# A transformer block: prologue split by batch, mask as a stacked row, scores and maxima tiles as 32-column matmuls

### Which function is being tuned?

```python
x = x + xattn(layernorm(x), ctx, ctx, mask)   # x 2x256x256, ctx 2x4096x256, 16 heads of 16
x = x + retention(layernorm(x))               # 4 heads, keys of 64, values of 128, rotary, gated
x = x + experts(layernorm(x))                 # 8 experts of 256x256, softmax gate, weights under 0.1 dropped

def xattn(query, key, value, mask):
    q, k, v = heads(query @ w_q.T + b_q), heads(key @ w_k.T + b_k), heads(value @ w_v.T + b_v)
    scores = where(mask, -inf, einsum('bhqd,bhkd->bhqk', q, k) / 4)   # mask 256x4096, True hides
    return merge(einsum('bhqk,bhkd->bhqd', softmax(scores), v)) @ w_o.T + b_o
```

### Which lines change?

The mask of the first key block is no longer added by matmuls with an identity. One row of it becomes a 97th row of the key stack, against ones in the query stack, and the maxima follow it as rows 98 to 100; a new term of the run-time test asks that this row holds for all queries. x is loaded, normalized, transposed and projected by batch; GpSimd cuts three of the four query groups and the second key group. The first warm-up has 12 matmuls and not 34, and those between the tiles are gone; half keys, queries, values and the counting of the mask stand there. The maxima of the first two groups are turned by matmuls straight onto partitions 96 to 99, and ScalarE copies them into the stack without a DMA. Each score or tile matmul of 128 output rows becomes four of 32 stationary columns. Near the end the layer norm, transposes and first projection of batch 0 stand earlier, and some matmuls of the tail change places. Cut to its core:

```diff
...
-WARM_UP, KEEP_WARM = 34, 3
-ODD_LATE, ODD_EARLY, ODD_AT = 256, 200, 7
+WARM_UP = 12
...
-            out.append((m - FIRST_TILES) // 2)
+            out.append((m - FIRST_TILES) * 2 // 3)
...
-ROWS_AT = {LAST_TILE[st] + 2: st for st in range(1, STAGES)}
+ROWS_AT = {LAST_TILE[st] + (2 if st > 1 else 1): st for st in range(1, STAGES)}
...
-LATER = {5: ("k", 3), 11: ("v", 0), 18: ("v", 1)}
+LATER = {10: ("k", 3), 12: ("v", 0), 18: ("v", 1)}
...
+            def load_x(b, loaded):
+                tiles = slice(QT * b, QT * b + QT)
+                sp.dma_start(x_in[:, tiles, :], a["x"][b * NQ:(b + 1) * NQ, :].rearrange("(t p) c -> p t c", p=P)).then_inc(loaded, 16)
+            load_x(0, s["x_loaded"])
...
+            load_x(1, s["x_second"])
             sp.dma_start(wv[:, :, :], a["wv"].rearrange("(c p) n -> p c n", p=P)).then_inc(s["wv_loaded"], 16)
-            sp.wait_ge(s["const_ready"], 1)
-            sp.dma_start(kstack[MROW:KROWS, :, :, :].rearrange("r b h k -> r (b h k)").rearrange("r (n k) -> r n k", k=512),
-                         onesb[:, :].unsqueeze(1).to_broadcast([3, NB * NH * CH // 512, 512])).then_inc(s["ones_loaded"], 16)
...
+            def stack_edges(n, loaded):
+                b, f = divmod(n, KIN)
+                sp.dma_start(kstack[MROW:KROWS, b, f * HF:(f + 1) * HF, :], edge[:, :].unsqueeze(1).to_broadcast([KROWS - MROW, HF, CH])
+                             ).then_inc(loaded, 16)
...
+            def stack_queries(n, ready):
...
+            def queries_cut(n):
+                b, f = divmod(n, KIN)
+                full, part = q_rest[:, n, :], qparts[f][:, :, b * NQ:(b + 1) * NQ]
+                pool.wait_ge(s["q_taken"], n)
+                pool.tensor_copy(part[:, 0, :], full).then_inc(s["q_hi"], 1)
+                pool.wait_ge(s["q_hi"], n)
+                pool.tensor_tensor(full, full, part[:, 0, :], ALU.subtract).then_inc(s["q_rested"], 1)
+                pool.wait_ge(s["q_rested"], n)
+                pool.tensor_copy(part[:, 1, :], full).then_inc(s["q_mid"], 1)
+                pool.wait_ge(s["q_mid"], n)
+                pool.tensor_tensor(part[:, 2, :], full, part[:, 1, :], ALU.subtract).then_inc(s["q_cut"], 1)
...
+            queries_cut(1)
+            scan()
+            pool.wait_ge(s["odd_ready"], 2)
+            keys_cut(only, 1)
+            pool.wait_ge(*only.key("k_cut", 1))
+            queries_cut(2)
+            queries_cut(3)
+            fast = is_fast(pool)
...
-            pe.wait_ge(s["const_ready"], 2)
+            pe.wait_ge(s["const_ready"], 1)
             warm_up(WARM_UP, S0)
...
+            def turn_first(b):
+                if b == 0:
+                    pe.wait_ge(s["ident_ready"], 16)
+                else:
+                    pe.wait_ge(*only.key("k_taken", 1))
+                for t in range(QT):
+                    pe.wait_ge(s["xn_ready"], QT * b + t + 1)
                     for f in range(KIN):
-                        mm = pe.transpose(bank[:, S0 + f, t * P:(t + 1) * P], xn[:, t, f * P:(f + 1) * P], ident[:, :])
+                        mm = pe.transpose(bank[:, S0, f * NQ + t * P:f * NQ + (t + 1) * P], xn[:, QT * b + t, f * P:(f + 1) * P], ident[:, :])
                 mm.then_inc(s["xnT_ready"], 1)
...
+            def queries(n):
+                b, f = divmod(n, KIN)
+                if n == 0:
+                    pe.wait_ge(s["wq_loaded"], 16)
+                pe.wait_ge(s["xnT_evac"], b + 1)
+                out = bank[:, S0 + 1, f * NQ:(f + 1) * NQ] if b else bank[:, QB + f, 0:NQ]
+                for i in range(KIN):
+                    mm = pe.matmul(out, wq[:, i, f * P:(f + 1) * P], xnT[:, i, b * NQ:(b + 1) * NQ], start=(i == 0), stop=(i == KIN - 1),
+                                   skip_group_check=True)
+                mm.then_inc(s["q_ready"], 1)
...
-                    hides = c.loop or half_ == 0
-                    mm = pe.matmul(out, qstack[0:MROW, h, b, qt * P:(qt + 1) * P], kstack[0:MROW, b, h, half_ * HC:(half_ + 1) * HC],
-                                   start=True, stop=not hides, skip_group_check=True)
...
+                    if not c.loop:
+                        for j4 in range(0, P, COLS):
+                            mm = pe.matmul(out[j4:j4 + COLS, :], qstack[0:MROW + 1, h, b, qt * P + j4:qt * P + j4 + COLS],
+                                           kstack[0:MROW + 1, b, h, half_ * HC:(half_ + 1) * HC], start=True, stop=True,
+                                           tile_position=(0, j4), skip_group_check=True)
...
-                    elif half_ == 0:
-                        pe.matmul(out[:, 0:P], identb[:, :], hide_q0[:, qt, :], start=False, stop=True, skip_group_check=True)
                 mm.then_inc(c["max_ready"], 1)
...
+            def first_rows():
...
+                pe.wait_ge(*only.at("max_cut", 1))
+                pe.wait_ge(*only.at("v_evac", NVP))
+                pe.wait_ge(s["odd_counted"], 1)
+                pe.wait_ge(s["ident_ready"], 16 + 1)
+                for half_, where in enumerate((XB, OB)):
+                    for hh in range(2):
+                        for qt in range(QT):
+                            mm = pe.matmul(bank[MROW:KROWS, where, hh * NQ + qt * P:hh * NQ + (qt + 1) * P],
+                                           mpart[:, 0, qt, :, 2 * half_ + hh], identb[:, :], start=True, stop=True,
+                                           tile_position=(0, MROW), skip_group_check=True)
+                    mm.then_inc(only["rows_turned"] if half_ else s["rows_begun"], 1)
...
+            def second_rows():
...
+                take_last_bank(only, "rows", 1)
+                for j in range(G):
+                    for qt in range(QT):
+                        mm = pe.transpose(xbank_b[MROW:KROWS, j * NQ + qt * P:j * NQ + (qt + 1) * P], mpart[:, 1, qt, :, j], identb[:, :],
+                                          tile_position=(0, MROW))
+                mm.then_inc(only["rows_turned"], 1)
...
-                hides = c.loop or kt == 0
                 for hh in range(2):
                     h = G * g + 2 * jj + hh
-                    mm = pe.matmul(out[:, hh * NQ:(hh + 1) * NQ], kstack[0:KROWS, b, h, kt * P:(kt + 1) * P], qstack[0:KROWS, h, b, :],
-                                   start=(hh == 0 or not hides), stop=not hides, skip_group_check=True)
-                if hides:
-                    hidden = hide_k[:, kt, :] if c.loop else hide_k0[:, :]
-                    mm = pe.matmul(out, identb[:, :], hidden.unsqueeze(1).to_broadcast([P, 2, NQ]),
+                    if not c.loop:
+                        for j4 in range(0, P, COLS):
+                            mm = pe.matmul(out[j4:j4 + COLS, hh * NQ:(hh + 1) * NQ], kstack[0:KROWS, b, h, kt * P + j4:kt * P + j4 + COLS],
+                                           qstack[0:KROWS, h, b, :], start=True, stop=True, tile_position=(0, j4), skip_group_check=True)
+                        continue
...
-                pe.wait_ge(s["ones_loaded"], 16)
...
+                    if n == 0 and not c.loop:
+                        pe.wait_ge(s["rows_copied"], 1)
                     scores(c, n, 1)
...
-                    if n in ROWS_AT:
+                    if n in ROWS_AT and ROWS_AT[n] == 1 and not c.loop:
+                        second_rows()
+                    elif n in ROWS_AT:
                         turn_rows(c, ROWS_AT[n])
...
-                    if n == AT_TURNED + 3 and not c.loop:
+                    if n == AT_TURNED + 2 and not c.loop:
                         attention_out(0)
                         attention_out(1)
+                if not c.loop:
+                    turn_first_half()
                 weighted(c, NU - 1)
+                if not c.loop:
+                    project_ret(0, 0)
                 turn_outputs(c, STAGES - 1)
...
             def tail_of_all():
-                def project_ret(t, m):
...
-                pe.wait_ge(s["late_loaded"], 16 * 10)
-                turn_xn("n2", 0)
-                turn_xn("n2", 1)
                 for t in range(TT - 1):
-                    project_ret(t, 0)
+                    if t:
+                        project_ret(t, 0)
                     if t == 0:
                         turn_at(2)
                         turn_at(3)
...
-            pe.wait_ge(s["wk_loaded"], 16)
-            keys(only, 0)
-            turn_first()
-            queries()
-            keys(only, 1)
-            values(only, 0)
-            values(only, 1)
             def odd_late():
...
+            def odd_sums():
                 pe.wait_ge(s["early_summed"], 2)
-                pe.matmul(bank[0:1, OB, ODD_ALL:ODD_ALL + 2], minus[:, :], early_sums[:, :], start=True, stop=True,
+                pe.wait_ge(s["uneven"], 1)
+                pe.matmul(bank[0:1, OB, ODD_ALL:ODD_SUMS], minus[:, :], early_sums[:, :], start=True, stop=True,
                           skip_group_check=True).then_inc(s["odd_summed"], 1)
...
```

(189 more changed lines are left out.)

308 lines of the change are left out of this document (158 added, 150 removed).

### What did one profiled run look like?

How to read it: one execution, slowest core, us unless ns; L and a number is a source line. 1 busy time by engine, 2 the same in 40 slices (tenths; PEclk the granted TensorE clock), 3 DMA queues, 4 the chain that set the end, 5 groups by cost and what they waited for, 6 DMA issues and landing times.

```text
span 246.8 us, 3909 instructions
## 1 busy us (share of the span) xinstructions
PE 228.2 (92%) x1454; PEld 127.7 (52%) x1454; DVE 149.2 (60%) x340; ACT 111.6 (45%) x234; POOL 25.0 (10%) x28
## 2 busy tenths in 40 slices
PE   7979998999999999999999898989898889899892
PEld 7846684444565645454544433534746763635340
DVE  1656494893836748787876063485457538586682
ACT  2143463565747567777777784323144041201000
POOL 7002340805400400000000000000000000000000
PEclk9999999999999999999999999999999999999999
DMA  6659996909008800460000000000000000000000
GB/s 198 201 128 222 341 228 119 335 6 227 1 0 203 230 4 0 114 230 1 3 4 3 1 3 0 0 1 0 3 0 0 0 1 3 1 0 21 23 28 25
DMA packets 14541, 17.94 MB, mean 73 GB/s; under 512 B 2468, under 2 KB 13620, under 8 KB 14516
## 3 DMA queue, kind: packets, MB, share of 16 engines
q1 hardware_dynamic: 13220, 17.28, 25.5%
q10 hardware_dynamic: 1295, 0.34, 0.9%
HBM read 9.79 MB, written 0.52 MB: 42 GB/s over the span
## 4 chain that ended last, share of the span: by engine, by line
PE 70%; DVE 18%; ACT 5%; issue 3%; DMA 2%; SPq 0%; POOL 0%; DVEq 0%; ACTq 0%; POOLq 0%
PE bank L740 10%; PE bank L724 9%; PE bank L923 8%; PE bank L678 8%; DVE cneg L1461 7%; PE bank L830 6%; PE bank L579 4%; PE bank L633 4%; PE bank L640 4%; PE bank L903 3%; PE bank L791 3%; DMA qstack<-xbo 2%; ACT prob L1147 2%; PE bank L811 1%; PE bank L728 1%
## 5 line engine op out<-in xcount | busy, mean ns | idle before, releaser
L1461 DVE TENSOR_REDUCE cneg<-bank 128x1 f32<-128x896 f32 x64 | 68.2, 1088 | 33.1 <-PE bank L678 33.0
L1147 ACT ACTIVATE prob<-bank 128x512 f32<-128x512 f32 x112 | 65.6, 598 | 25.5 <-PE bank L724 17.0
L724 PE MATMUL bank<-qstack,kstack 99*128 99x256 bf16 x224 | 42.3, 274 | 1.7 <-ACT k_full L1100 0.8
L678 PE MATMUL bank<-kstack,qstack 96*128 96x448 bf16 x128 | 38.6, 354 | 0.8 <-DMA qstack<-xbo 0.4
L740 PE MATMUL bank<-prob,vals 128*32 128x256 f32 x448 | 35.8, 391 | 0.4 <-ACT prob L1147 0.4
L724 PEld LDWEIGHTS bank<-qstack,kstack 99*128 99x128 bf16 x224 | 17.5, 97 | 25.5 <-issue 12.1
L830 PE MATMUL bank<-w_late,xnT 128*128 128x512 f32 x48 | 22.0, 595 | 0.3 <-ACT xnT L1176 0.3
L678 PEld LDWEIGHTS bank<-kstack,qstack 96*128 96x128 bf16 x128 | 12.5, 98 | 9.6 <-DVE cneg L1461 1.7
L923 PE MATMUL bank<-ctxT,xnT 128*128 128x512 f32 x32 | 17.1, 616 | 0.3 <-DVE x_in L1641 0.3
L1641 DVE SCALAR_TENSOR_TENSOR x_in<-bank,nwts,x_in 128x256 f32<-128x256 f32 x32 | 15.5, 484 | 2.5 <-PE bank L923 1.4
L923 PE MATMUL bank<-kpart,xnT 128*128 128x512 f32 x32 | 16.3, 592 | 0.0
(11 more groups left out here) (142 smaller groups left out, 260.4 us busy)
## 6 DMA issues: line engine op xcount, KB each, us to landing
kstack<-kpart SPq DMA_DIRECT2D x24, 224.0 KB, 4.5
w_late<-in_w_ret SPq DMA_DIRECT2D x1, 1536.0 KB
mask_all<-in_mask SPq DMA_DIRECT2D x2, 512.0 KB, 6.0
ctxT<-in_w_exp SPq DMA_DIRECT2D x1, 1024.0 KB
kpart<-in_w_exp SPq DMA_DIRECT2D x1, 1024.0 KB
ctxT<-in_ctxT SPq DMA_DIRECT2D x2, 448.0 KB, 6.2
ctxT<-in_ctxT SPq DMA_DIRECT2D x1, 896.0 KB, 9.4
qstack<-acc SPq DMA_DIRECT2D x6, 128.0 KB, 6.4
```

The source lines that it names most:

```text
L678: mm = pe.matmul(out, qstack[0:MROW, h, b, qt * P:(qt + 1) * P], kstack[0:MROW, b, h, half_ * HC:(half_ + 1) * HC], start=True, stop=not h ...
L724: mm = pe.matmul(out[:, hh * NQ:(hh + 1) * NQ], kstack[0:KROWS, b, h, kt * P:(kt + 1) * P], qstack[0:KROWS, h, b, :], start=(hh == 0 or no ...
L1147: act.activation(prob[:, n % PROBS, :], bank[:, S0 + jj, :], ACT.Exp).then_inc(c["prob_ready"], 1)
L1461: dve.tensor_reduce(cneg[:, st % 2, i:i + 1], bank[:, pair:pair + 2, 0:HC], AXXY, ALU.max, negate=True).then_inc(c["max_read"], 1)
```

### What were the times without the change?

| | before |
|---|---|
| time, median of 3 runs | 248.68 us (247.86 to 248.99) |
| profiled execution: time, span | 248.6 us, 246.8 us |
| PE busy (TensorE matmul) | 228.2 us, 92% |
| DVE busy (VectorE) | 149.2 us, 60% |
| ACT busy (ScalarE) | 111.6 us, 45% |
| POOL busy (GpSimd) | 25.0 us, 10% |
| granted TensorE clock, mean | 1.0 of full |

### What was expected?

It took a chain up to 43 us, then packed TensorE to about 150 us, as the bounds. 248.7 - 6 (prologue) - 11 (steady part) - 2 (tail) = 229.7, with new waits 231 us; range 222 to 241.

### Did it help?

Change in run time: -6.9%.

The changed kernel takes 232.11 us (median of 4, 230.96 to 234.58) against 248.84 us (median of 4, 247.86 to 249.57). The ratio is 0.9315, 95% interval 0.9262 to 0.9367; it leaves out the changed kernel's profiled execution, which counts as slow, being over 1.5% above the fastest (the median of the other three is 232.06 us).

A forecast was written before the change was run, and what follows sets the result against it.

The forecast's parts named there:

- Mask matmuls: Steady part: a mask matmul costs 0.06 us in each of 64 tiles and 0.22 us in each of 16 scores; 7.3 us gone.
- 32-column form: Steady part: 0.14 us saved at each change of form, up to 8 us over 56; half counted, 11 us with the masks.
- The forecast's rival: Scores and tiles: four 32-column matmuls cost 0.07 us more than one wide; 352 quads add 25 us, about 258 us; slower 0.06.
- Prologue: Stretch before the steady part: gains of 2.5, 2.9 and 2 us, counted as 6 of 7.4 us because the chain of maxima stays.
- The shorter warm-up: Start of the prologue: first keys stand behind 12 warm-up matmuls, not 34; 2.5 us gained, less a cold start already taken off.
- The halved queries, transposes and copies: Prologue: queries' 1.97 us halve; transposes, copy and cutting act on 256 columns instead of 512; together 2.9 us gained.
- What stood behind the maxima: End of prologue: half of the 3.22 us keys and the counting move between tiles, copies of the maxima row replace them; 2 us.
- Tail: End of the kernel: first projection (1.72 us) moves ahead of the last outputs and layer norms move up; 2 us gained.

### Why was the prediction right?

It forecast 231 us, range 222 to 241, faster; 232.11 us was measured.

**Main cause.** TensorE (matrix multiplication) set the pace of the 56 attention steps, and the change took out of them the matmuls that added the mask, and the changes between 128-column and 32-column matmuls. From the first score to the end of the last weighted matmuls (those with the values) they shrank from 107.5 to 97.8 us, 9.7 of the 16.7 us gained. The two parts that do it were measured alone. The kernel before without its mask matmuls took 242.79 us, 5.9 less than 248.68, and its steps 101.9 us; with scores and tiles (the matmuls whose maxima VectorE takes) in 32 columns as well it took 239.55, 3.2 less again, and its steps 96.8 us. Putting the 128-column form back into the changed kernel alone cost 3.3 us (235.41).

**Mask matmuls, 7.3 us forecast, 5.9 measured.** The forecast priced 64 mask matmuls in tiles at 0.06 us and 16 in scores at 0.22. The mechanism held: in the middle of the steps a group of seven lost 0.87 us, where eight tiles and two scores at these prices give 0.92. The sum counted 0.6 us too much for the ten tiles ahead of the steps, where VectorE's maxima (1.09 us each) and not TensorE are on the chain; where the other 0.8 us went is open, but the first three groups lost only 0.7 to 0.8 us each.

**32-column form, 4 us forecast, 3.2 to 3.3 measured.** The forecast took four 32-column matmuls to run side by side, 0.14 us to be lost in each step at the change of form, 8 us in all, and counted half of it, for want of slack in the other engines. That four run side by side at full rate was right: eight weighted ones took 0.43 us, and a score or tile takes no longer in a step than one wide matmul. The forecast's rival, 0.07 us more for each set of four and 258 us in all, did not occur. Mis-sized were two terms that cancel, which is luck. The changes of form cost 0.25 us a step and not 0.14: 0.14 on the weighted matmuls and 0.11 on the first scores after them. And half was a guess. In a group of seven steps 0.88 us of 1.75 is had, because a tile now waits for VectorE's maxima (a step of 1.81 us instead of 1.55, 0.5 us lost), because transposes of outputs stay at 128 columns (0.2), and because the next group's maxima arrive late by DMA (under 0.2). So the reason given, little slack in the other engines, holds for VectorE; ScalarE's pair of exponentials fills 1.25 us, which is also TensorE's work in the shortest steps, and cost nothing visible. In the steps of the traces the form is worth 5.1 us (101.9 to 96.8) or 5.9 us (103.8 to 97.8). About 1 us of it is lost again in the first tiles, which stand between 128-column matmuls; the rest of the distance to 3.3 us lies in the scatter of the starts.

**Prologue, 6 us forecast, about 5 measured.** The first score came at 43.15 us before. In a median execution of the changed kernel, whose span is near 230.1 us, it comes by an estimate at 230.1 - 97.8 - 94.2 = 38.1 us, with steps and tail as in its trace. The forecast added up three terms, 2.5 + 2.9 + 2, and took off 1.4.

- The shorter warm-up was given 2.5 us; with 34 warm-up matmuls back the changed kernel took 235.30 us, so it is worth 3.2.
- The halved queries, transposes and copies were given 2.9 us and brought about 0.5: with the long warm-up in both, first keys to first tile took 15.66 us before and 15.12 after. The step that failed is that the old chain through queries, cutting and stacking would stay the one that counts. TensorE works in program order, and the transposes of the second batch and two more value blocks now stand ahead of the first tile. In the trace whose first keys ran at the full clock TensorE is on the chain without a break from the queries to that tile, where a DMA of 5.28 us was before.
- What stood behind the maxima was given 2 us. From turning the first maxima into rows to the first score it fell from 5.0 to 1.4 us, since no keys, counting or DMA stand there. Up to that turn the tiles, with more work between them, took 1.3 us longer in the trace with the long warm-up (13.1 against 11.8 us), so 2.3 net.

Between those tiles a new limit came near: in four of the five traces with this prologue the chain runs through a context load of about 9 us that a later half block of keys needs. TensorE waited for it 0.7 us at most.

**Tail, 2 us forecast, 1.9 in the traces.** From the end of the last weighted matmuls to the end it fell from 96.2 to 94.2 us. With the start of the tail put back the kernel took 233.87 us, 1.8 more, within the spread of the runs (0.7 more without the profiled executions); the traces show 1.7 us for this part.

**What stays open.** The parts measured alone, 5.9 + 3.2 + 3.2 + 1.8 = 14.1 us, leave 2.6 us to the rest, mostly the rows without a DMA and the work moved between tiles; those were not run alone. In the steps that rest costs about 1 us, 97.8 against the 96.8 us of the kernel before with only the masks out and the 32-column form in.

### What carries over to other kernels?

Where a stretch is bound by TensorE and holds one kind of matmul in 32-column form, bring its neighbours into the same form: the saving is the cost of each change, 0.25 us a step here, less what the next engine then takes back, here VectorE's maxima. When a chain is made shorter by halving its pieces, read what stands next in TensorE's program order before the result is used, since that becomes the chain. A profile of one execution can be its kernel's unluckiest; check the granted clock of a stretch before comparing it.

### What was not expected of the hardware?

A change between the 128-column and the 32-column form cost time in both directions: 0.14 us on eight 32-column matmuls between wide ones (0.57 against 0.43 us), and 0.11 us in the first wide matmuls after them (0.33 against 0.22). The Trainium skill, "TensorE: Matmul & The Clock Gate", section "Why this matters for your kernels", in its row on small-M matmuls, has outputs at partitions 32j run concurrently in distinct column groups; eight f32 matmuls of 256 columns in 0.43 us agree: one after another they would take 1.72 us, as the four f32 matmuls of 512 columns of a projection do.

The clock at the first keys differed between executions of the same start code. After 1.27, 2.48, 2.68 and 3.77 us without matmuls its mean over the keys was 1.00, 0.68, 0.66 and 0.55 of full (2.4 GHz), and the keys took 3.26, 4.77, 4.96 and 5.87 us. With the long warm-up and no gap it was 1.00, and the kernel still lost, since the keys then began at 11.39 us.
